# A two-layer graph network: ScalarE's edge norms in two groups of four, and TensorE's edge transposes behind the second product of the node update

## The chip, the cores and the metric

One core of a Trainium2 chip runs the whole kernel. The metric is the device time of one execution in microseconds. Before the change the median of three runs is 2338.21 us (2336.64 to 2338.73).

TensorE multiplies matrices and writes to PSUM, ScalarE and VectorE read PSUM and work on rows, GpSimd adds rows and issues gathers and scatters, SyncE issues most other DMAs. Each engine works through its own queue in the order in which the program issues instructions, and the engines meet through semaphores.

## The reference

There are 100000 nodes with 128 features and 25000 edges, sorted by destination. Data are f32. Two layers follow one another:

- Layer one: `h = relu(layernorm(x))`. For each edge a message is `relu([h[src], h[dst], edge_attr] @ msg_W1 + b) @ msg_W2 + b`, and the messages are summed by destination. For each node `u = relu([h, sum] @ upd_W1 + b)`, `updated = u @ upd_W2 + b`, and `x1 = x + layernorm(h + updated) * gamma + beta`.
- Layer two: `h = relu(layernorm(x1))`, messages from `[h[src], edge_attr]` through W1a and W1b, their mean by destination, `out = x1 + relu([h, mean, u0] @ W2a + b) @ W2b + b`, with one global row u0.

Most nodes receive no message; their sum is zero.

## The kernel before, in words

The kernel has two stages. The first runs over all nodes, 98 pairs of groups with 1024 nodes each (8 tiles of 128 rows), as if no node received a message, through both layers. Beside them it runs the 49 groups of 512 edges through layer one, with x gathered for both ends of each edge, and writes the true x1 rows of the destinations to a scratch table. The second stage repeats layer two for the 49 edge groups and scatters the rows over the output. The change lies in the first stage alone.

The first stage is a pipeline over steps `s`, written out by hand: each engine has one loop over `s`, and in it one block of code per job, with the number of the pair or edge group on which the job works at that step (`p = s + 1`, `p = s - 2`, `e = k` with `k = s // 2`, and so on). The order of the blocks is the order in the engine's queue. An edge group takes two steps: an even step (`even and edge(e)`) and the odd one after it. No planner moves anything.

TensorE's queue in an even step, by lines: transposes of xn into psT (the next pair, line 326 called at the head of the step), the edge update's second product into psV, the second-layer node product into psD with its bias rows (lines 350 and 353), the first update product of the node pair from hT into psU ("u product", line 427), the transposes of x1n into psT (line 433), then the transposes of the normalised x[src] and x[dst] rows of an edge group into psU ("edge transposes", lines 434 to 443), the second update product from uT into psD ("d product", line 459), and the two products of layer two, into psV and psU ("v1 product" and "v0 product", lines 469 and 474). The odd step is alike, with the edge message product into psV (line 408) at its head, behind the xn transposes, and the edge update's first product (lines 450 to 452) where the even step has the edge transposes.

ScalarE's queue in a step: norms of the node pair into xn (8 instructions, one a tile, line 531, called at the head), the relus that empty psV and psU into v1T and v0T (lines 569 and 571), one square root for a batch of row statistics (line 574), in odd steps the relu of the edge messages mT (line 581), the relu that empties psT into hT (line 589), norms into x1n (8 instructions, line 595), in even steps the edge norms of x[src] into xsn and of x[dst] into xdn (4 and 4, lines 601 and 604), the relu of psU into uT (line 610), that of psT into h1T (line 616), and in even steps that of psU into sdT (line 622).

The waits that matter: the edge transposes write psU, so they wait for xsn, for uT, which is read from psU, and in their second half for xdn. The d product waits for uT and for psD to be read out by VectorE (`N["out"]`). The v1 product waits for h1T, the v0 product for sdT, since it overwrites psU. The xn transposes of the next step wait for xn, and the edge message product of the odd step for sdT and for v1T, which is read from psV. ScalarE's sdT waits for the edge transposes.

VectorE computes the row statistics (line 672), their variances, reciprocal (line 689) and shift, the sum t of xn and the d product (line 835), the two halves of the output (line 819) and the segmented sums. GpSimd adds bias rows (line 941) and issues the gathers, and SyncE the loads and stores; none of their code is changed.

Of the kernel before, what the change touches and what calls it, by code (L numbers as in the profile page):

```python
# [12 lines left out]
TILES = 4  # L13
GROUP = TILES * P
PAIR_TILES = 2 * TILES
PAIR = 2 * GROUP
# [12 lines left out]
def build(nc, x, edge_attr_T, src_cols, dst_cols, next_cols, dst_rows, prev_rows,  # L29
# [16 lines left out]
    with ctx:  # L46
# [148 lines left out]
        def pair(p):  # L195
            return 0 <= p < NP

        def edge(e):
            return 0 <= e < EG
# [123 lines left out]
        def _(pe):  # L323
            def transposes(ps, src, n):
                for j in range(n):
                    last = pe.transpose(tile(ps, j), tile(src, j), ident[:, :])  # L326
                return last
# [13 lines left out]
            def rows_product(ps, parts, weights, first, n):  # L341
                for j in range(first, first + n):
                    for h, part in enumerate(parts):
                        last = pe.matmul(tile(ps, j), tile(part, j), weights[:, h, :], start=(h == 0),  # L344
                                         stop=(h == len(parts) - 1))
                return last
# [35 lines left out]
            for s in range(FIRST, END):  # L382
                k = s // 2
                even = s % 2 == 0
                p = s + 1
                if pair(p):
                    pe.wait_ge(N["xn"], p + 1)
                    if pair(p - 4):
                        pe.wait_ge(N["h1T"], p - 4 + 1)
                    transposes(psT, n_xn[p % 2], PAIR_TILES).then_inc(N["hT_ps"], 1)  # L390
                if s == -1:
                    pe.wait_ge(node_w_in, 32)
                    fold_first()
                e = k - 1
                if even and edge(e):
                    pe.wait_ge(A["uT"], e + 1)
                    if pair(s - 3):
                        pe.wait_ge(N["v1T"], s - 3 + 1)
                    rows_product(psV, [a_uT], upd_W2s, 0, TILES).then_inc(A["o_ps"], 1)
                e = k  # L400
                if not even and edge(e):
                    pe.wait_ge(A["sdT"], e + 1)
                    pe.wait_ge(a_attr_in[e % 2], landed(e, 2))
                    if pair(s - 3):
                        pe.wait_ge(N["v1T"], s - 3 + 1)
                    if e == 0:
                        pe.wait_ge(L["count"], 1)
                    product(psV_lo, msg_W1s, 0, [(0, a_sdT[:, 0:GROUP]), (1, a_sdT[:, GROUP:PAIR]), (2, a_attrT[e % 2][:, :])]
                            ).then_inc(A["m_ps"], 1)
                p = s - 3  # L410
                if pair(p):
                    if p == 0:
                        pe.wait_ge(bias_rows_in, 48)
                    pe.wait_ge(N["v0T"], p + 1)
                    pe.wait_ge(N["v1T"], p + 1)
                    if pair(p + 3):
                        pe.wait_ge(N["t"], p + 3 + 1)
                    else:
                        pe.wait_ge(N["out"], p - 1 + 1)
                    for half_ in range(2):  # L420
                        biased_rows_product(psD, [n_v0T[p % 2], n_v1T[p % 2]], W2bs, TILES * half_).then_inc(N["o_ps"], 1)
                p = s + 1
                if pair(p):
                    pe.wait_ge(N["hT"], p + 1)
                    if pair(p - 4):
                        pe.wait_ge(N["v0T"], p - 4 + 1)
                    pair_product(psU, upd_W1s, 0, 0, n_hT[p % 2]).then_inc(N["u_ps"], 1)
                p = s - 2
                if pair(p):
                    pe.wait_ge(N["x1n"], p + 1)  # L430
                    if pair(p + 3):
                        pe.wait_ge(N["hT"], p + 3 + 1)
                    transposes(psT, n_x1n[p % 2], PAIR_TILES).then_inc(N["h1T_ps"], 1)
                e = k
                if even and edge(e):
                    pe.wait_ge(A["xsn"], e + 1)
                    if pair(s + 1):
                        pe.wait_ge(N["uT"], s + 1 + 1)
                    if pair(s - 3):
                        pe.wait_ge(N["v0T"], s - 3 + 1)  # L440
                    transposes(psU[:, 0:GROUP], a_xsn, TILES)
                    pe.wait_ge(A["xdn"], e + 1)
                    transposes(psU[:, GROUP:PAIR], a_xdn[e % 2], TILES).then_inc(A["sd_ps"], 1)
                if not even and edge(e):
                    if e == 0:
                        pe.wait_ge(W["dve"], 3)
                        pe.wait_ge(W["rows_in"], 96)
                    pe.wait_ge(A["sum"], e + 1)
                    pe.wait_ge(a_counts_in, landed(e, 1, 2))
                    pe.matmul(psV_hi, msg_upd_rows[:, :], a_counts[:, :], start=True, stop=False)  # L450
                    pe.matmul(psV_hi, upd_W1s[:, 0, :], a_sdT[:, GROUP:PAIR], start=False, stop=False)  # L451
                    pe.matmul(psV_hi, msg_upd_W[:, 0, :], a_sum[e % 2][:, :], start=False, stop=True  # L452
                              ).then_inc(A["u_ps"], 1)
                p = s + 1
                if pair(p):
                    pe.wait_ge(N["uT"], p + 1)
                    if pair(p - 4):
                        pe.wait_ge(N["out"], p - 4 + 1)
                    rows_product(psD, [n_uT[p % 2]], upd_W2s, 0, PAIR_TILES).then_inc(N["d_ps"], 1)
                if s == -1:  # L460
                    fold_second()
                p = s - 2
                if pair(p):
                    pe.wait_ge(N["h1T"], p + 1)
                    if even and edge(k - 1):
                        pe.wait_ge(A["t"], k - 1 + 1)
                    if not even and edge(k):
                        pe.wait_ge(A["uT"], k + 1)
                    pair_product(psV, W2as, 0, 1, n_h1T[p % 2]).then_inc(N["v1_ps"], 1)
                    if even and edge(k):  # L470
                        pe.wait_ge(A["sdT"], k + 1)
                    if not even and pair(s + 1):
                        pe.wait_ge(N["uT"], s + 1 + 1)
                    pair_product(psU, W2as, 0, 0, n_h1T[p % 2]).then_inc(N["v0_ps"], 1)
# [43 lines left out]
        def _(act):  # L518
# [5 lines left out]
            def col(k):  # L524
                return cols[:, k:k + 1]

            def norm(b, first, n, dst, src, func=ACT.Relu):
                r = b % 2
                for j in range(n):
                    c = first + j  # L530
                    last = act.activation(tile(dst, j), tile(src, j), func,  # L531
                                          bias=an.shift[r][:, c:c + 1], scale=an.rstd[r][:, c:c + 1])
                return last
# [17 lines left out]
            for s in range(FIRST, END):  # L551
# [20 lines left out]
                if -2 <= s <= LAST_BATCH:  # L572
                    act.wait_ge(S["var"], s + 3)
                    act.activation(an.sd[s % 2][:, :], an.sumsq[s % 2][:, :], ACT.Sqrt, bias=eps[:, :], scale=1.0 / D
                                   ).then_inc(S["sd"], 1)
                e = k
                if not even and edge(e):
                    act.wait_ge(A["m_ps"], e + 1)
                    if edge(e - 1):
                        act.wait_ge(A["sum"], e - 1 + 1)  # L580
                    relu(a_mT[:, :], psV_lo, col(MSG_B1)).then_inc(A["mT"], 1)
# [9 lines left out]
                if pair(p):  # L591
# [1 line left out]
                    if pair(p - 2):  # L593
                        act.wait_ge(N["h1T_ps"], p - 2 + 1)
                    norm(p + 2, X1, PAIR_TILES, n_x1n[p % 2], n_x1[p % 4]).then_inc(N["x1n"], 1)
                e = k
                if even and edge(e):
                    act.wait_ge(S["norms"], 2 * e - 1 + 3)
                    if edge(e - 1):
                        act.wait_ge(A["sd_ps"], e - 1 + 1)  # L600
                    norm(2 * e - 1, XS, TILES, a_xsn, a_xs[e % 2]).then_inc(A["xsn"], 1)
                    if edge(e - 2):
                        act.wait_ge(A["t"], e - 2 + 1)
                    norm(2 * e - 1, XD, TILES, a_xdn[e % 2], a_xd[e % 4]).then_inc(A["xdn"], 1)
                p = s + 1
                if pair(p):
                    act.wait_ge(N["u_ps"], p + 1)
                    if pair(p - 2):
                        act.wait_ge(N["d_ps"], p - 2 + 1)
                    relu(n_uT[p % 2][:, :], psU[:, :], col(UPD_B1)).then_inc(N["uT"], 1)  # L610
                p = s - 2
                if pair(p):
                    act.wait_ge(N["h1T_ps"], p + 1)
# [458 lines left out]
```

## Time and profile before

| | |
|---|---|
| median of three runs | 2338.21 us |
| profiled execution | 2340.09 us |
| its span, first to last instruction | 2338.3 us |
| mean granted TensorE clock | 0.987 |
| busy share of TensorE, VectorE, GpSimd, ScalarE | 94%, 83%, 80%, 69% |

The busy shares are those of the whole span. The granted clock is in parts of the full one. In a time line a row is one group of like instructions that follow one another: its start, its duration from the first start to the last recorded end (so neighbouring rows overlap a little), and in brackets the idle time before it with what ended it.

### The profile page before, as it was taken

Reading aid. Unit: us, or ns where it says so; the run is one execution under the profiler, and the core shown is the slowest. Engines: PE = TensorE matmul, PEld = TensorE weight load, DVE = VectorE, ACT = ScalarE, POOL = GpSimd, SP = SyncE. Lnnn points to the kernel's source line nnn. Section 1 sums busy time; section 2 is a strip of 40 time slices with the busy share of each in tenths; the row PEclk is TensorE's granted clock in tenths of the full one; section 3 lists DMA queues with packets and bytes.
Section 4 is the critical chain, followed back from the end, with each engine's and each line's share of the span. In section 5 each row is a group of like instructions: output and inputs, shape, how many; then the busy total and the mean of one; then the engine's idle time right before and its main releaser. Section 6 shows DMA issues by size and latency. Waiting matters only on the chain.

```text
span 2338.3 us, 38040 instructions
## 1 busy us (share of the span) xinstructions
PE 2209.0 (94%) x11138; PEld 1446.2 (62%) x11138; DVE 1950.4 (83%) x7314; ACT 1607.0 (69%) x3092; POOL 1877.9 (80%) x1527
## 2 busy tenths in 40 slices
PE   3899999999999999999999999999968999999997
PEld 2566666666666666666666666666644555555554
DVE  7899999999999999999999999999847677677663
ACT  3688888888888888888888888888833433334332
POOL 5788888888888888888888888888627888888876
PEclk8999999999999999999999999999989999999999
DMA  5546555564655556465555646555444444444441
GB/s 147 142 135 175 165 157 159 163 182 142 175 164 157 159 164 183 140 175 163 157 159 163 183 139 176 163 158 150 126 132 125 140 132 132 134 140 132 133 132 55
DMA packets 185564, 351.16 MB, mean 150 GB/s; under 512 B 37833, under 2 KB 90839, under 8 KB 185358
## 3 DMA queue, kind: packets, MB, share of 16 engines
q1 hardware_dynamic: 131150, 245.61, 31.2%
q0 software_dynamic: 51744, 101.48, 19.9%
q8 instruction: 90, 1.47, 0.3%
q10 hardware_dynamic: 2464, 1.64, 0.2%
q14 instruction: 116, 0.95, 0.2%
HBM read 220.91 MB, written 129.25 MB: 150 GB/s over the span
## 4 chain that ended last, share of the span: by engine, by line
PE 81%; POOL 9%; issue 5%; DVE 2%; ACT 1%; DMA 1%; POOLq 0%; SPq 0%; ACTq 0%; DVEq 0%
PE psD L353 17%; PE psU L331 16%; PE psV L331 16%; PE psT L326 8%; PE psD L344 8%; POOL out L931 4%; POOL room L927 4%; PE psD L331 3%; PE psD L350 3%; PE psU L326 2%; PE psV L451 2%; PE psU L344 2%; PE psV L452 2%; PE psV L344 2%; PE psV L450 1%
## 5 line engine op out<-in xcount | busy, mean ns | idle before, releaser
L531 ACT ACTIVATE room<-room,an_shift,an_rstd 128x128 f32<-128x128 f32 x1568 | 623.1, 483 | 10.1 <-DVE an_shift L691 7.0
L672 DVE BATCH_NORM_STATS2 an_stats<-room 128x6 f32<-128x128 f32 x2352 | 481.4, 277 | 9.3 <-DMA room<-x 5.9
L353 PE MATMUL psD<-W2bs,room 128*128 128x128 f32 x3136 | 402.1, 281 | 0.0
L353 PEld LDWEIGHTS psD<-W2bs,room 128*128 128x128 f32 x3136 | 364.8, 191 | 44.4 <-issue 44.4
L931 POOL DMA_INDIRECT row_map_scratch<-edge_row,rowidx x196 | 294.2, 1501 | 59.7 <-issue 59.7
L326 PEld LDWEIGHTS psT<-ident,room 128*128 128x128 f32 x1960 | 230.4, 142 | 172.0 <-issue 163.4
L927 POOL DMA_INDIRECT src_row<-row_map_scratch,srcc x196 | 286.4, 1461 | 59.7 <-issue 59.7
L326 PE MATMUL psT<-ident,room 128*128 128x128 f32 x1960 | 256.3, 274 | 45.7 <-ACT room L531 25.1
L941 POOL TENSOR_TENSOR room<-room,free_b 128x1024 f32<-128x1024 f32 x98 | 232.2, 2369 | 38.1 <-DVE room L707 23.0
L521 ACT ACTIVATE room<-psT 128x1024 f32<-128x1024 f32 (+1 forms) x294 | 251.3, 873 | 11.2 <-PE psT L326 11.2
L927 POOL DMA_INDIRECT room<-x_scratch,src_row x196 | 197.0, 1005 | 75.8 <-issue 57.0
L931 POOL DMA_INDIRECT out<-room,rowidx x196 | 205.1, 1046 | 61.8 <-issue 52.6
L927 POOL DMA_INDIRECT a_room<-x,dstc x196 | 193.0, 985 | 61.7 <-issue 55.4
L927 POOL DMA_INDIRECT a_room<-x,srcc x196 | 193.2, 986 | 59.3 <-issue 59.2
L835 DVE TENSOR_TENSOR room<-room,psD 128x1024 f32<-128x1024 f32 x98 | 119.6, 1221 | 120.7 <-PE psD L344 120.7
L699 DVE SCALAR_TENSOR_TENSOR room<-room,an_mean,free_b 128x128 f32<-128x128 f32 x784 | 215.9, 346 | 1.7
L707 DVE SCALAR_TENSOR_TENSOR room<-room,an_rstd,free_b 128x128 f32<-128x128 f32 x784 | 213.7, 343 | 0.0
L522 ACT ACTIVATE room<-psV,cols 128x512 f32<-128x512 f32 x98 | 62.0, 684 | 214.6 <-PE psV L331 214.6
L344 PEld LDWEIGHTS psD<-upd_W2s,room 128*128 128x128 f32 x1568 | 189.9, 195 | 26.3 <-issue 23.5
L331 PE MATMUL psU<-room,upd_W1s 128*128 128x512 f32 x392 | 188.4, 604 | 13.9 <-ACT room L521 13.9
L344 PE MATMUL psD<-upd_W2s,room 128*128 128x128 f32 x1568 | 194.2, 278 | 1.2 <-ACT room L522 1.2
L331 PE MATMUL psV<-room,W2as 128*128 128x512 f32 x392 | 185.2, 595 | 3.1 <-ACT room L521 2.2
(118 smaller groups left out, 3943.9 us busy)
## 6 DMA issues: line engine op xcount, KB each, us to landing
room<-x SPq DMA_DIRECT2D x98, 512.0 KB
room<-x POOLq DMA_DIRECT2D x98, 512.0 KB, 6.3
x_scratch<-room SPq DMA_DIRECT2D x98, 512.0 KB, 3.4
out<-room SPq DMA_DIRECT2D x98, 512.0 KB, 4.2
a_room<-edge_attr_T SPq DMA_DIRECT2D x49, 256.0 KB, 3.5
a_same<-same_scratch SPq DMA_DIRECT2D x49, 256.0 KB, 3.2
x_scratch<-a_room SPq DMA_DIRECT2D x49, 256.0 KB, 4.6
room<-x_scratch SPq DMA_DIRECT2D x49, 256.0 KB, 3.0
```

The source lines that it names most:

```text
L326: last = pe.transpose(tile(ps, j), tile(src, j), ident[:, :])
L331: last = pe.matmul(ps, weights[:, row, h * P:(h + 1) * P], part, start=(k == 0), stop=(k == len(parts) - 1))
L344: last = pe.matmul(tile(ps, j), tile(part, j), weights[:, h, :], start=(h == 0), stop=(h == len(parts) - 1))
L353: last = pe.matmul(tile(ps, j), tile(part, j), weights[:, h, :], start=False, stop=(h == len(parts) - 1 and j == first + TILES - 1))
L521: return act.activation(out_, in_, ACT.Relu)
L531: last = act.activation(tile(dst, j), tile(src, j), func, bias=an.shift[r][:, c:c + 1], scale=an.rstd[r][:, c:c + 1])
L672: last = dve.bn_stats(norms.stats[b % 2][:, first + j, :], tile(src, j))
L699: last = dve.scalar_tensor_tensor(out=tile(t, j), in0=tile(t, j), scalar=an.mean[r][:, c:c + 1], in1=gamma_b, op0=ALU.subtract, op1=ALU.mult)
L707: last = dve.scalar_tensor_tensor(out=tile(dst, j), in0=tile(t, j), scalar=an.rstd[r][:, c:c + 1], in1=beta_b, op0=ALU.mult, op1=ALU.add)
L927: pool.indirect_dma_start(out=dst, out_offset=None, in_=table, in_offset=bass.IndirectOffsetOnAxis(ap=idx, axis=0)).then_inc(semaphore, 16)
L931: pool.indirect_dma_start(out=table, in_=src, in_offset=None, out_offset=bass.IndirectOffsetOnAxis(ap=idx, axis=0), bounds_check=n_nodes - ...
L941: return pool.tensor_tensor(tiles(t), tiles(t), row.unsqueeze(1).broadcast_to([P, n, P]), ALU.add)
```

## The change

ScalarE's edge norms, which stood together between the x1 norms and uT, are split. Those of x[src] go behind the square root, ahead of hT. Those of x[dst] go behind uT, ahead of h1T. On TensorE the edge transposes of the even step go behind the d product; the odd step's edge product keeps its place. Waits and counts are the same, each with its block.

```diff
--- before.py
+++ after.py
@@ -432,15 +432,6 @@
                         pe.wait_ge(N["hT"], p + 3 + 1)
                     transposes(psT, n_x1n[p % 2], PAIR_TILES).then_inc(N["h1T_ps"], 1)
                 e = k
-                if even and edge(e):
-                    pe.wait_ge(A["xsn"], e + 1)
-                    if pair(s + 1):
-                        pe.wait_ge(N["uT"], s + 1 + 1)
-                    if pair(s - 3):
-                        pe.wait_ge(N["v0T"], s - 3 + 1)
-                    transposes(psU[:, 0:GROUP], a_xsn, TILES)
-                    pe.wait_ge(A["xdn"], e + 1)
-                    transposes(psU[:, GROUP:PAIR], a_xdn[e % 2], TILES).then_inc(A["sd_ps"], 1)
                 if not even and edge(e):
                     if e == 0:
                         pe.wait_ge(W["dve"], 3)
@@ -457,6 +448,16 @@
                     if pair(p - 4):
                         pe.wait_ge(N["out"], p - 4 + 1)
                     rows_product(psD, [n_uT[p % 2]], upd_W2s, 0, PAIR_TILES).then_inc(N["d_ps"], 1)
+                e = k
+                if even and edge(e):
+                    pe.wait_ge(A["xsn"], e + 1)
+                    if pair(s + 1):
+                        pe.wait_ge(N["uT"], s + 1 + 1)
+                    if pair(s - 3):
+                        pe.wait_ge(N["v0T"], s - 3 + 1)
+                    transposes(psU[:, 0:GROUP], a_xsn, TILES)
+                    pe.wait_ge(A["xdn"], e + 1)
+                    transposes(psU[:, GROUP:PAIR], a_xdn[e % 2], TILES).then_inc(A["sd_ps"], 1)
                 if s == -1:
                     fold_second()
                 p = s - 2
@@ -574,6 +575,11 @@
                     act.activation(an.sd[s % 2][:, :], an.sumsq[s % 2][:, :], ACT.Sqrt, bias=eps[:, :], scale=1.0 / D
                                    ).then_inc(S["sd"], 1)
                 e = k
+                if even and edge(e):
+                    act.wait_ge(S["norms"], 2 * e - 1 + 3)
+                    if edge(e - 1):
+                        act.wait_ge(A["sd_ps"], e - 1 + 1)
+                    norm(2 * e - 1, XS, TILES, a_xsn, a_xs[e % 2]).then_inc(A["xsn"], 1)
                 if not even and edge(e):
                     act.wait_ge(A["m_ps"], e + 1)
                     if edge(e - 1):
@@ -593,21 +599,17 @@
                     if pair(p - 2):
                         act.wait_ge(N["h1T_ps"], p - 2 + 1)
                     norm(p + 2, X1, PAIR_TILES, n_x1n[p % 2], n_x1[p % 4]).then_inc(N["x1n"], 1)
-                e = k
-                if even and edge(e):
-                    act.wait_ge(S["norms"], 2 * e - 1 + 3)
-                    if edge(e - 1):
-                        act.wait_ge(A["sd_ps"], e - 1 + 1)
-                    norm(2 * e - 1, XS, TILES, a_xsn, a_xs[e % 2]).then_inc(A["xsn"], 1)
-                    if edge(e - 2):
-                        act.wait_ge(A["t"], e - 2 + 1)
-                    norm(2 * e - 1, XD, TILES, a_xdn[e % 2], a_xd[e % 4]).then_inc(A["xdn"], 1)
                 p = s + 1
                 if pair(p):
                     act.wait_ge(N["u_ps"], p + 1)
                     if pair(p - 2):
                         act.wait_ge(N["d_ps"], p - 2 + 1)
                     relu(n_uT[p % 2][:, :], psU[:, :], col(UPD_B1)).then_inc(N["uT"], 1)
+                e = k
+                if even and edge(e):
+                    if edge(e - 2):
+                        act.wait_ge(A["t"], e - 2 + 1)
+                    norm(2 * e - 1, XD, TILES, a_xdn[e % 2], a_xd[e % 4]).then_inc(A["xdn"], 1)
                 p = s - 2
                 if pair(p):
                     act.wait_ge(N["h1T_ps"], p + 1)
```

## Rows read from the trace of the kernel before

**Rows 1.** the head of the page: the span.

```profile
span 2338.3 us, 38040 instructions
```

**Rows 2.** two stretches: us, busy us of each engine (instructions), TensorE's granted clock, DMA.

```profile
60.00:100.00 40.00, 29.41 (x133) 19.95 (x132) 30.32 (x121) 25.49 (x52) 31.03 (x25) 0.87 0.44 116
...
400.00:434.10 34.10, 33.35 (x184) 22.85 (x183) 31.58 (x124) 28.32 (x55) 29.21 (x23) 1.00 0.58 164
```

**Rows 3.** waits: engine, line, releaser: us in total, times, longest.

```profile
PE psU L326 <- issue: 35.2, 47, 0.8
```

**Rows 4.** TensorE's time line (start, us, line, what, count, [idle]): steady edge transposes, first, last.

```profile
119.51 1.06 PE L326 MATMUL psU<-ident,a_room 128*128 128x128 f32 x8 [0.75 <-issue]
...
1687.43 1.07 PE L326 MATMUL psU<-ident,a_room 128*128 128x128 f32 x8 [0.57 <-issue]
```

**Rows 5.** TensorE's time line, an even step with edges and what follows.

```profile
831.72 1.88 PE L331 MATMUL psU<-room,upd_W1s 128*128 128x512 f32 x4
833.44 1.04 PE L326 MATMUL psT<-ident,room 128*128 128x128 f32 x8
835.22 1.06 PE L326 MATMUL psU<-ident,a_room 128*128 128x128 f32 x8 [0.75 <-issue]
836.12 1.95 PE L344 MATMUL psD<-upd_W2s,room 128*128 128x128 f32 x16
837.91 1.88 PE L331 MATMUL psV<-room,W2as 128*128 128x512 f32 x4
839.63 1.88 PE L331 MATMUL psU<-room,W2as 128*128 128x512 f32 x4
841.35 1.04 PE L326 MATMUL psT<-ident,room 128*128 128x128 f32 x8
842.22 1.88 PE L331 MATMUL psV<-room,msg_W1s 128*128 128x512 f32 x4
```

**Rows 6.** ScalarE's time line beside it; [idle before it <- releaser].

```profile
826.57 0.32 ACT L574 ACTIVATE an_sd<-an_sumsq,eps 128x36 f32<-128x36 f32 x1
826.78 1.01 ACT L521 ACTIVATE room<-psT 128x1024 f32<-128x1024 f32 x1
827.86 3.19 ACT L531 ACTIVATE room<-room,an_shift,an_rstd 128x128 f32<-128x128 f32 x8
830.95 3.18 ACT L531 ACTIVATE a_room<-a_room,an_shift,an_rstd 128x128 f32<-128x128 f32 x8
834.03 1.09 ACT L522 ACTIVATE room<-psU,cols 128x1024 f32<-128x1024 f32 x1
835.03 1.01 ACT L521 ACTIVATE room<-psT 128x1024 f32<-128x1024 f32 x1
836.32 1.03 ACT L521 ACTIVATE room<-psU 128x1024 f32<-128x1024 f32 x1 [0.29 <-PE psU L326]
837.24 3.17 ACT L531 ACTIVATE room<-room,an_shift,an_rstd 128x128 f32<-128x128 f32 x8
840.32 1.10 ACT L522 ACTIVATE room<-psV,b2a_full 128x1024 f32<-128x1024 f32 x1
841.55 1.12 ACT L522 ACTIVATE room<-psU,b2a_full 128x1024 f32<-128x1024 f32 x1
842.58 0.33 ACT L574 ACTIVATE an_sd<-an_sumsq,eps 128x36 f32<-128x36 f32 x1
845.00 0.69 ACT L522 ACTIVATE a_room<-psV,cols 128x512 f32<-128x512 f32 x1 [2.10 <-PE psV L331]
```

**Rows 7.** VectorE's time line beside it: out adds, t add, reciprocal.

```profile
832.54 1.29 DVE L819 TENSOR_TENSOR room<-psD,room 128x512 f32<-128x512 f32 x2
...
838.11 1.22 DVE L835 TENSOR_TENSOR room<-room,psD 128x1024 f32<-128x1024 f32 x1 [1.19 <-PE psD L344]
...
844.02 0.36 DVE L689 RECIPROCAL an_rstd<-an_sd 128x36 f32<-128x36 f32 x1
```

**Rows 8.** GpSimd's time line beside it: the add into xn.

```profile
834.76 2.38 POOL L941 TENSOR_TENSOR room<-room,free_b 128x1024 f32<-128x1024 f32 x1
```

## Prediction

> **What bounds the kernel now.** I read the page first, then the list of waits, then the time lines of TensorE, ScalarE, VectorE and GpSimd over the same two steps, and last a table of stretches. The profiled execution took 2340.09 us, its span is 2338.3 us [rows 1], so 1.8 us lie around it; the median of the runs is 2338.21 us. I work out differences in the span and add them to the median.
>
> TensorE sets the end. In a stretch of 34.1 us of the first stage it is busy 33.35 us, VectorE 31.58, GpSimd 29.21 and ScalarE 28.32 [rows 2]. Its one steady wait there is the one before the transposes of the edge rows into psU (line 326 over psU): 47 times, 35.2 us in all, 0.75 us each [rows 3]. The list names no engine as its releaser; the transposes begin 0.19 us after ScalarE has gone on from uT (below), so I read it as the wait for uT. The first and the last of these 47 transposes start at 119.51 and 1687.43 us [rows 4]; 46 periods between them make 34.085 us for a pair of steps, an even one with edges and an odd one. The second stage is not touched. So the question is what one such pair gains or loses.
>
> The time line of TensorE through an even step shows what the change moves [rows 5]: node u product 831.72, node x1 transposes 833.44, edge transposes 835.22, d product 836.12, v1 product 837.91, v0 product 839.63; then the odd step opens with the next node's x transposes at 841.35 and the edge message product at 842.22. From start to start these take 0.90 (edge transposes), 1.79 (d), 1.72, 1.72 and 0.87 us.
>
> ScalarE beside it [rows 6]: the square root 826.57, hT 826.78, the eight X1 norms 827.86, the eight edge norms 830.95, uT 834.03, h1T 835.03, sdT 836.32 (waited 0.29 us for the edge transposes), then the odd step's eight x norms 837.24, v1T 840.32, v0T 841.55. Start to start: an eight of norms 3.08 us, so a four 1.54; uT 1.00, sdT 0.92. Not shown without a wait behind them are hT, which I take like sdT (the same form, 0.92), and v1T, which I take like uT (1.00).
>
> Two lags: ScalarE starts 0.20 us after TensorE's next operation begins (836.12 to 836.32); TensorE starts 0.19 us after ScalarE's next instruction begins (835.03 to 835.22) [rows 5, 6].
>
> **The change part by part.** No instruction is added or removed; only places in two queues change. All times below are for the pair shown, as offsets in the old clock.
>
> *Norms of x[src] ahead of hT.* They go behind the square root: 826.78 to 828.32. hT then runs until 829.24, X1 until 832.33. The u product needs hT at 831.72 and the x1 transposes need X1 at 833.44, so both stay covered, by 2.3 and 0.9 us. Cost nothing here; without the cover it would be up to 1.54 us a pair. Their inputs were normalised a step earlier.
>
> *uT.* Before, uT started at 834.03 because ScalarE was still in the edge norms (no idle time in its row). The u product ends when its next operation starts, at 833.44, so uT could have started at 833.64. Now ScalarE is free at 832.33 and uT does start at 833.64: 0.39 us earlier. Its next instruction begins at 834.64 and TensorE goes on at 834.83.
>
> *What goes on is now the d product.* The old wait is not removed, it is handed over: the edge transposes waited for uT, because they overwrite psU, and d waits for uT because it reads it. The only work that covers uT is in both orders the x1 transposes. So TensorE's stall shrinks by 0.39 us, not by 0.75. d also needs psD emptied by VectorE's adds that start at 832.54 and last 1.29 us [rows 7]: done a microsecond ahead.
>
> *The second product ahead of the edge transposes.* d 834.83 to 836.62, edge transposes to 837.52, v1 to 839.24, v0 to 840.96. The x[dst] norms run 834.64 to 836.18, in time for the transposes. h1T follows until 837.18; with the lag 837.37, and v1 wants it at 837.52: cover 0.15 us only. v0 needs sdT, which ends about 838.64 plus lag, against 839.24.
>
> *What is late next.* sdT waits for the edge transposes, and these are now 1.79 us further back than uT. It starts at 837.72 instead of 836.32. It stands in ScalarE's queue ahead of the odd step's x norms, v1T and v0T. So the x norms run 838.64 to 841.72 (before 837.24 to 840.32), and v1T to 842.72. TensorE wants the x transposes at 840.96 and can start them at 841.72 + 0.19 = 841.91: a wait of 0.95 us where it had 0.84 us to spare (841.35 against 840.51). They end at 842.78; the message product needs v1T out of psV and starts at 842.91 instead of 842.22. That is +0.69 us for the pair: 0.39 saved against two new waits of 0.95 and 0.13. In one line: old order 835.22 + 0.90 + 1.79 + 1.72 + 1.72 + 0.87 = 842.22; new order 834.83 + 1.79 + 0.90 + 1.72 + 1.72 + 0.95 + 0.87 + 0.13 = 842.91.
>
> Behind that point nothing pays it back. In the odd step ScalarE waits 2.10 us for the message product before mT [rows 6] and so starts from TensorE again; every pair loses the same. An operation that ends a wait runs a little longer for its first weight load (transposes 0.90 behind the wait against 0.87), so I add 0.03 and take 0.72 us.
>
> *Other queues.* VectorE: d comes 1.3 us earlier (it used to wait 1.19 us for it at 838.11), and the gain is waited away at the odd step's d. Its reciprocal at 844.02 needs the square root behind v0T, which moves from 842.58 [rows 6] to about 843.7: nearly no slack left, but VectorE has 2.5 us of idle time a pair [rows 2, 7]. GpSimd: its add into the x[dst] rows waits for the edge transposes, now ready at 837.72, while its previous add ends at 837.14 [rows 8]: 0.6 us, inside its 4.9 us of idle or stretched time a pair. SP: the x load behind the x norms is issued 1.4 us later, for use two steps (34 us) later; a load's ring of four covers it. GpSimd's gather into the x[src] buffer waits for those norms, which are now earlier. No DMA is added.
>
> *Ends of the stage.* Of the 47 pairs the last has no next x norms: it saves 0.39. The first two pairs (before 119 us) run with waits of other kinds and a granted clock of 0.87 [rows 2]; there hT is waited for, so the x[src] norms may cost up to 1.54 us a step, and uT is freed of up to 1.54 to 3.08 us of norms. I bound the two together by -3.1 and +3.1 and take 0.
>
> Sum: 46 x 0.72 - 0.4 = +32.7 us; 2338.2 + 32.7 = **2370.9 us**, 1.4% slower. With 0.5 us a pair (the release of TensorE by norms faster than by a psU reading) it is +23, with 0.95 (both new waits with a full exposed weight load, and v1 late by its thin cover) +44; with the start's bounds 2358 to 2385.
>
> **Rivals.**
> *The gain stays and nothing is paid (faster).* Mechanism: the x norms of the odd step are done when TensorE comes to them, as now. It then keeps 0.39 us in 47 pairs, 18.3 us: 2319.9 us. For it: the odd step shows 0.84 us of spare time at the x transposes, and ScalarE is idle 17% of the stretch. Against: the idle time lies before sdT and mT, not between sdT and the x transposes. It decides at 0.95 us: sdT would have to start that much sooner than the edge transposes end. Chance 0.09.
> *Even.* The new wait is about 0.4 us and eats the gain: within 4.7 us of 2338. It needs ScalarE's lag to be half a microsecond shorter than both lags read. Chance 0.05.
> *The clock goes down.* A pair would now have three stalls of about 0.5, 0.95 and 0.13 us instead of one of 0.9. In the stretch 60 to 100 us, with busy TensorE 29.41 of 40 us, the granted clock was 0.87, a mixture of 1.2 and 2.4 GHz; between 400 and 434 us, with the old stall in it, 1.00 [rows 2]. At 0.87 the work of a pair, 34.09 less the stall (835.22 - 833.44 - 0.87 = 0.91) = 33.2 us, would become 38.1, +5.6 us a pair with the stalls, some 2600 us. Against: 0.5 us more idle time a pair leaves TensorE at 95%. Chance 0.02. The Trainium skill, in "TensorE: Matmul & The Clock Gate", section "A second HAM failure mode: psum-queue depth-cycling", tells of a kernel whose many short idles between groups of matmuls made the gate swing between its two levels; by that the time would be this rival's, and the stretch at 1.00 with a stall in every pair speaks against it.
> *Slower by more without the clock:* v1 waits for h1T and VectorE for the square root in the same pair; above 2385. Chance 0.04.
>
> **How the numbers follow.** The forecast has 0.80 (slower by 1.4%). Faster by over 0.2% (4.7 us, about what this kernel's measurement can tell from none): 0.09. Same: 0.05. Slower: 0.80 + 0.02 + 0.04 = 0.86. The range 2354 to 2386 holds the forecast with its bounds and leaves out the faster and even cases, the clock and the largest loss, 0.20.
>
> **What would show it.** Right: the period between edge transposes grows from 34.09 to 34.8 us; the wait before psU's transposes is gone, one of about 0.4 us stands before the d product, and a new one of some 0.9 us before the x transposes of odd steps, released by ScalarE's norms (line 531); ScalarE's uT waits for TensorE in even steps and sdT starts about 4 us behind uT instead of 2.3; the granted clock stays 1.00. Wrong: no wait before the x transposes, or the stall at d as long as the one it replaces, or a wait at v1.

## The result: slower by 1.5%

The changed kernel takes 2373.28 us (median of four runs, 2369.34 to 2376.55) against 2337.43 us before (four runs, 2336.21 to 2338.73). The ratio is 1.0153, with a 95% interval of 1.0138 to 1.0168: 35.9 us slower, where 32.7 were forecast. The profiled execution took 2376.55 us.

TensorE's time line through an even step of the changed kernel, the one that answers to [rows 5]; columns as there:

```profile
853.24 1.04 PE L326 MATMUL psT<-ident,room 128*128 128x128 f32 x8
854.61 2.05 PE L344 MATMUL psD<-upd_W2s,room 128*128 128x128 f32 x16 [0.34 <-ACT room L523]
856.50 1.04 PE L326 MATMUL psU<-ident,a_room 128*128 128x128 f32 x8
857.38 1.88 PE L331 MATMUL psV<-room,W2as 128*128 128x512 f32 x4
859.10 1.88 PE L331 MATMUL psU<-room,W2as 128*128 128x512 f32 x4
861.73 1.09 PE L326 MATMUL psT<-ident,room 128*128 128x128 f32 x8 [0.75 <-ACT room L532]
862.82 1.96 PE L331 MATMUL psV<-room,msg_W1s 128*128 128x512 f32 x4
864.61 1.02 PE L331 MATMUL psV<-a_room,msg_W1s 128*128 128x512 f32 x2
```

The x1 transposes begin at 853.24. The wait ahead of the edge transposes is gone, and the d product, which took their place, begins 1.37 us behind the x1 transposes (it was 1.78 for the edge transposes). The new wait stands ahead of the odd step's x transposes: 0.75 us by its row, and 861.73 - 859.10 - 1.72 = 0.91 us from start to start. The message product then begins 1.09 us behind those transposes instead of 0.87. From the x1 transposes to the message product it is 9.58 us; in [rows 5] it is 8.78 us.

ScalarE over the same time, which answers to [rows 6]:

```profile
846.59 1.64 ACT L532 ACTIVATE a_room<-a_room,an_shift,an_rstd 128x128 f32<-128x128 f32 x4
...
853.44 1.12 ACT L523 ACTIVATE room<-psU,cols 128x1024 f32<-128x1024 f32 x1 [1.24 <-PE psU L331]
854.46 1.63 ACT L532 ACTIVATE a_room<-a_room,an_shift,an_rstd 128x128 f32<-128x128 f32 x4
...
857.58 1.02 ACT L522 ACTIVATE room<-psU 128x1024 f32<-128x1024 f32 x1 [0.58 <-PE psU L326]
858.50 3.17 ACT L532 ACTIVATE room<-room,an_shift,an_rstd 128x128 f32<-128x128 f32 x8
861.57 1.10 ACT L523 ACTIVATE room<-psV,b2a_full 128x1024 f32<-128x1024 f32 x1
862.57 1.10 ACT L523 ACTIVATE room<-psU,b2a_full 128x1024 f32<-128x1024 f32 x1
```

The x[src] norms stand behind the square root (846.59), uT no longer follows straight on the norms but waits 1.24 us for the u product, and sdT begins 4.14 us behind uT (857.58 - 853.44) where it began 2.29 us behind it. The x norms and v1T follow sdT without a gap.

The waits of TensorE that answer to [rows 3], and the first and the last of its 47 steady edge transposes, which answer to [rows 4] (columns as there):

```profile
PE psT L326 <- ACT room L532: 63.2, 51, 20.6
...
PE psD L344 <- ACT room L523: 18.0, 49, 1.2
```

```profile
122.61 1.04 PE L326 MATMUL psU<-ident,a_room 128*128 128x128 f32 x8
...
1730.18 1.04 PE L326 MATMUL psU<-ident,a_room 128*128 128x128 f32 x8
```

Between 122.61 and 1730.18 lie 46 periods, 34.947 us each. Before it was 34.085: **+0.862 us a pair**, 39.7 us for 46.

What is left is outside the steady part. The second stage's first transposes and the end of the span stand thus, before and after:

```profile
1756.62 1.09 PE L326 MATMUL psT<-ident,room 128*128 128x128 f32 x4 [19.09 <-DVE room L898]
```

```profile
1797.49 1.09 PE L326 MATMUL psT<-ident,room 128*128 128x128 f32 x4 [19.04 <-DVE room L900]
```

The first stage is 40.9 us longer: 39.7 in the 46 periods, 1.6 ahead of them (the x1 transposes of the first steady pair begin at 119.35 instead of 117.73; the forecast had 0 ± 3.1 for the start), less 0.4 in the last pair. From there to the end of the span it is 581.7 us before (2338.3 - 1756.6) and 577.2 after (2374.7 - 1797.5). No line of that stage is changed; in the profile of before one of its rounds (products of line 331 into psU at 2288.25 and 2304.16) took 15.9 us where most take 11.2 to 11.9 (one in each profile takes 13.2 or more), and in the eight experiments below the stage took 576 to 579 us. So the difference of the two spans, 36.4 us, is 40.9 us of loss in the first stage less 4.5 us by which the second stage of the one profile before was long. Whether the medians hold such a round too can't be said, as each kernel was profiled once, in an execution above its median: 2340.09 us before, longer than any of its four runs, and 2376.55 us after, the longest of its four. So the figures for a pair come from one execution each, and the medians differ by 35.9 us.

### The profile page after: what moved, and what is told of

Read it like the earlier page. It is cut to its first block, busy times and chain, and to the rows that moved or that the text cites. A ratio compares the mean times of both kernels' runs of the same rounds, so it can differ in the third digit from the quotient of the medians.

```text
span 2374.7 us, 38040 instructions
## 1 busy us (share of the span) xinstructions
PE 2232.3 (94%) x11138; PEld 1444.6 (61%) x11138; DVE 1950.8 (82%) x7314; ACT 1599.3 (67%) x3092; POOL 1876.4 (79%) x1527
## 3 DMA queue, kind: packets, MB, share of 16 engines
q8 instruction: 90, 1.47, 0.3%
## 4 chain that ended last, share of the span: by engine, by line
PE 73%; ACT 10%; POOL 9%; issue 6%; DVE 1%; DMA 1%; POOLq 0%; SPq 0%; ACTq 0%; DVEq 0%
PE psD L353 16%; PE psV L331 13%; PE psU L331 13%; PE psD L344 8%; PE psT L326 7%; ACT room L532 7%; POOL out L933 4%; POOL room L929 4%; PE psD L331 3%; PE psD L350 3%; ACT room L523 3%; PE psV L442 2%; PE psU L326 2%; PE psV L443 2%; PE psV L344 2%
## 5 line engine op out<-in xcount | busy, mean ns | idle before, releaser
L929 POOL DMA_INDIRECT src_row<-row_map_scratch,srcc x196 | 302.0, 1541 | 59.7 <-issue 59.7
L933 POOL DMA_INDIRECT row_map_scratch<-edge_row,rowidx x196 | 271.3, 1384 | 59.7 <-issue 59.7
L943 POOL TENSOR_TENSOR room<-room,free_b 128x1024 f32<-128x1024 f32 x98 | 232.1, 2369 | 36.4 <-DVE room L709 25.0
L344 PE MATMUL psD<-upd_W2s,room 128*128 128x128 f32 x1568 | 199.5, 281 | 18.0 <-ACT room L523 18.0
L837 DVE TENSOR_TENSOR room<-room,psD 128x1024 f32<-128x1024 f32 x98 | 119.1, 1215 | 113.1 <-POOL room L943 101.4
L523 ACT ACTIVATE room<-psU,cols 128x1024 f32<-128x1024 f32 x98 | 109.3, 1116 | 145.4 <-PE psU L331 145.4
```

The source lines that it names most:

```text
L523: return act.activation(out_, in_, ACT.Relu, bias=bias)
L929: pool.indirect_dma_start(out=dst, out_offset=None, in_=table, in_offset=bass.IndirectOffsetOnAxis(ap=idx, axis=0)).then_inc(semaphore, 16)
L933: pool.indirect_dma_start(out=table, in_=src, in_offset=None, out_offset=bass.IndirectOffsetOnAxis(ap=idx, axis=0), bounds_check=n_nodes - ...
L943: return pool.tensor_tensor(tiles(t), tiles(t), row.unsqueeze(1).broadcast_to([P, n, P]), ALU.add)
```

## Experiments

Times are medians of four or more runs, ratios against the kernel before on the same chip, with 95% intervals. "Pair" is the period between edge transposes, from the trace.

**1. TensorE's half alone**

```
TensorE:  x1 transposes, [edge transposes,] d  ->  x1 transposes, d, edge transposes
ScalarE:  as before (8 edge norms, then uT)
```

> TensorE's half of the change alone: the d product stands ahead of the edge transposes, ScalarE's edge norms stay eight in a row ahead of uT. Theory (the loss comes from sdT: it waits for edge transposes that now stand behind d, and the next step's x norms and v1T queue behind sdT on ScalarE): d starts as late as the edge transposes did (1.78 us behind the end of the u product), so everything is 0.4 us later than in the changed kernel: +1.3 us a pair, some 2397 us. Rival (the loss comes from the x[dst] norms that now stand behind uT): no norms stand there, so no loss, about 2337 us.

2405.70 us, ratio 1.0300 (1.0281 to 1.0319): 69 us slower, and worse than the whole change. A pair takes 35.55 us ((1759.36 - 124.03) / 46). TensorE and ScalarE in one pair:

```profile
868.65 1.04 PE L326 MATMUL psT<-ident,room 128*128 128x128 f32 x8
870.73 2.05 PE L344 MATMUL psD<-upd_W2s,room 128*128 128x128 f32 x16 [1.04 <-ACT room L523]
...
877.84 1.09 PE L326 MATMUL psT<-ident,room 128*128 128x128 f32 x8 [0.75 <-ACT room L532]
```

```profile
863.41 3.19 ACT L532 ACTIVATE room<-room,an_shift,an_rstd 128x128 f32<-128x128 f32 x8 [0.40 <-DVE an_shift L692]
...
869.58 1.10 ACT L523 ACTIVATE room<-psU,cols 128x1024 f32<-128x1024 f32 x1
...
873.70 1.02 ACT L522 ACTIVATE room<-psU 128x1024 f32<-128x1024 f32 x1 [2.11 <-PE psU L326]
```

The rival is out: no norms stand behind uT, and the loss is there, with the same wait of 0.75 us ahead of the x transposes. ScalarE waits 2.11 us for the edge transposes before sdT, so it is not short of time. d begins 2.08 us behind the x1 transposes, 0.30 later than the 1.78 I reckoned with, since ScalarE's X1 norms waited 0.40 us for VectorE's shift. The trace shows where that comes from: GpSimd's add into the x[dst] rows waits 2.54 us for the late edge transposes (at 838.09), its add into xn ends only at 857.57, and VectorE's t of the odd step waits 2.17 us for it (at 857.67); from t to the shift it is 5.51 us here and before. A pair so loses 1.47 us (35.55 - 34.085) instead of 1.3, which is most of the 9 us above the expected time.

**2. ScalarE's half alone**

```
ScalarE:  x[src] norms behind the square root, x[dst] norms behind uT
TensorE:  as before (edge transposes, then d)
```

> ScalarE's half of the change alone: norms in two groups of four, TensorE in the old order. Theory: uT is 0.4 us earlier, but the second half of the edge transposes now stands on TensorE ahead of d and waits for the x[dst] norms, which end 1.5 us behind uT: +0.7 us a pair, some 2370 us, with the wait inside the transposes into psU and none ahead of the next x transposes. Rival (only TensorE's new order costs): the 0.39 us are kept, 2319 us.

2368.52 us, ratio 1.0141 (1.0121 to 1.0161), as the theory had it (2370).

```profile
849.68 0.63 PE L326 MATMUL psU<-ident,a_room 128*128 128x128 f32 x4 [0.38 <-issue]
851.17 0.66 PE L326 MATMUL psU<-ident,a_room 128*128 128x128 f32 x4 [0.86 <-ACT a_room L531]
```

```profile
PE psU L326 <- ACT a_room L531: 41.0, 49, 0.9
```

uT's wait falls to 0.38 us, and the second four of the transposes waits 0.86 us for the x[dst] norms. A pair takes 34.794 us ((1719.54 - 119.00) / 46), 0.71 more than before. So the loss is not TensorE's order alone: each half loses, each by a wait of its own. Together they lose 0.86 us a pair and not 1.47 + 0.71 = 2.18, for two reasons: with d in between, the x[dst] norms are in time (no wait of 0.86), and with the norms split, uT is earlier, so that d waits 0.34 us where it waits 1.04 in run 1.

**3. The gain without the loss**

```diff
-                e = k
-                if even and edge(e):            # x[src] norms ahead of uT
+                e = k + 1
+                if not even and edge(e):        # x[src] norms in the odd step before
                     ... norm(2 * e - 1, XS, ...)
+                e = k
+                if even and edge(e):
                     ... norm(2 * e - 1, XD, ...)
```

> The x[src] norms go into the odd step before, behind its X1 norms, where ScalarE waits 1.65 us for the u product; the x[dst] norms stay ahead of uT; TensorE in the old order. Theory: uT starts 0.39 us earlier in even steps, nothing else moves back: -0.39 us in 47 pairs, about 2319 us; the wait ahead of the edge transposes falls from 0.75 to about 0.36 us. Rival (the wait ahead of the edge transposes isn't ScalarE's lateness but TensorE's own): 2337 us.

2327.73 us, ratio 0.9964 (0.9952 to 0.9977): faster, by half of what the theory said. The wait ahead of the edge transposes falls as forecast, but not in all pairs:

```profile
860.47 1.06 PE L326 MATMUL psU<-ident,a_room 128*128 128x128 f32 x8 [0.38 <-issue]
...
1641.38 1.07 PE L326 MATMUL psU<-ident,a_room 128*128 128x128 f32 x8 [0.59 <-issue]
```

A pair takes 33.83 us ((1675.10 - 118.73) / 46), 0.25 less than before where 0.39 was expected. In the early pairs the wait is 0.38 us, late in the stage 0.59 (mean 0.45 over 47). Up to the 860.47 of the first row, a pair takes 33.715 us, 0.37 less than before: there the theory holds nearly whole. In the pairs after that it takes 33.94. Late in the stage ScalarE's X1 norms come late, because VectorE's t had waited for GpSimd's add into xn:

```profile
1629.82 1.22 DVE L837 TENSOR_TENSOR room<-room,psD 128x1024 f32<-128x1024 f32 x1 [2.04 <-POOL room L943]
```

```profile
1635.55 3.19 ACT L531 ACTIVATE room<-room,an_shift,an_rstd 128x128 f32<-128x128 f32 x8 [0.83 <-DVE an_shift L693]
```

So ScalarE's lateness was the first 0.39 us of the stall, and GpSimd stands right behind it. I had not seen that in the prediction, nor in this expectation.

**4. The same norms, TensorE in the new order**

```
ScalarE:  as in 3 (no norms behind uT)
TensorE:  as in the changed kernel (d, then edge transposes)
```

> The norms as in the run before (no norms behind uT), but TensorE in the new order, d ahead of the edge transposes. Theory: uT on time, d goes on at once, and still sdT has to wait for transposes behind d: the same +0.86 us a pair as in the changed kernel, 2373 to 2378 us, with the same wait ahead of the x transposes of odd steps. Rival (the x[dst] norms behind uT push h1T, sdT and the x norms back): nothing is behind uT now, so the time falls to about 2319 us.

2377.18 us, ratio 1.0174 (1.0157 to 1.0191). A pair takes 34.948 us ((1730.83 - 123.24) / 46), the same as in the changed kernel to 0.001 us.

```profile
854.09 1.12 ACT L523 ACTIVATE room<-psU,cols 128x1024 f32<-128x1024 f32 x1 [0.73 <-PE psU L331]
855.11 1.01 ACT L522 ACTIVATE room<-psT 128x1024 f32<-128x1024 f32 x1
858.22 1.02 ACT L522 ACTIVATE room<-psU 128x1024 f32<-128x1024 f32 x1 [2.10 <-PE psU L326]
```

h1T now runs straight behind uT, and then ScalarE waits 2.10 us for the edge transposes before sdT. The x[dst] norms, which the rival blames, are out of the way and nothing is won. What sets the loss is when TensorE makes the edge transposes, and what queues behind sdT.

**5. sdT on another engine**

```diff
 ... (the waits move with it)
-                    relu(a_sdT[:, :], psU[:, :]).then_inc(A["sdT"], 1)          # ScalarE
+                    dve.tensor_scalar(a_sdT[:, :], psU[:, :], 0.0, None, ALU.max).then_inc(A["sdT"], 1)   # VectorE, behind t
```

> The changed kernel, with sdT made by VectorE (a maximum with zero, behind t and ahead of t's statistics) instead of ScalarE. Theory (the x norms and v1T are late because they queue behind sdT on ScalarE): the wait of 0.75 us ahead of the x transposes of odd steps, released by ScalarE's norms, goes. The v0 product then waits some 0.5 us for VectorE's sdT, and VectorE gets 1.2 us of work more in a pair where it had 2.5 us to spare: between 2338 and 2360 us, at any rate clearly under 2373. Rival (the x norms are late by themselves, by TensorE's products or by statistics): the wait stays and the time is 2373 us or more.

2359.68 us, ratio 1.0095 (1.0078 to 1.0112), at the upper end of the range.

```profile
848.36 1.88 PE L331 MATMUL psV<-room,W2as 128*128 128x512 f32 x4
850.88 1.99 PE L331 MATMUL psU<-room,W2as 128*128 128x512 f32 x4 [0.65 <-DVE room L837]
852.70 1.04 PE L326 MATMUL psT<-ident,room 128*128 128x128 f32 x8
853.58 1.88 PE L331 MATMUL psV<-room,msg_W1s 128*128 128x512 f32 x4
```

```profile
PE psU L331 <- DVE room L837: 22.4, 37, 1.1
...
PE psD L344 <- DVE room L816: 8.9, 14, 0.9
```

The wait ahead of the x transposes is gone: they follow the v0 product after 1.82 us, with no idle time, and the message product follows after 0.88. So the x norms were late because of sdT in front of them. The rest of the loss has another place: v0 waits for VectorE's sdT 37 times, 22.4 us in all (0.65 in the pair shown), and d waits 14 times for psD, because VectorE is late. A pair takes 34.61 us ((1713.74 - 121.59) / 46), 0.53 more than before.

**6. Half the work between**

```
TensorE:  x1 transposes, 4 tiles of d, edge transposes, 4 tiles of d
ScalarE:  as in the changed kernel
```

> The changed kernel, with the edge transposes between the first four and the last four tiles of the d product in even steps. Theory (sdT is late by as much work as stands between uT and the edge transposes): sdT comes 0.9 us sooner, less 0.2 us for the x[dst] norms, which the second half of the transposes now meets; of the +0.86 us a pair some 0.1 us is left: 2335 to 2346 us. Rival (any order with d ahead costs the whole, as the norms behind uT are what is late): 2373 us.

2341.61 us (ten runs), ratio 1.0020 (1.0010 to 1.0029): 4.7 us slower. A pair takes 34.261 us ((1695.01 - 118.99) / 46): +0.18 where the whole d in front costs +0.86 and the old order 0.

```profile
842.12 1.88 PE L331 MATMUL psU<-room,W2as 128*128 128x512 f32 x4
843.90 1.09 PE L326 MATMUL psT<-ident,room 128*128 128x128 f32 x8
844.99 1.96 PE L331 MATMUL psV<-room,msg_W1s 128*128 128x512 f32 x4
```

The loss is not in proportion to the work put in front. sdT begins 3.65 us behind the x1 transposes (839.76 - 836.11), 0.69 sooner than in the changed kernel, and the wait ahead of the x transposes falls from 0.91 us to 0.06 (843.90 - 842.12 - 1.72). That fits a slack which pays for the first part of the delay; three orders alone don't show where it ends.

**7. An order that covers uT**

```diff
 even steps:
-    psD product (both halves), u product, x1 transposes, edge transposes, d
+    psD product (first half), u product, psD product (second half), x1 transposes, edge transposes, d
 ScalarE: x[src] norms as in 3; uT, then the x[dst] norms
```

> Another order, from the old one: the x[src] norms in the odd step before, uT ahead of the x[dst] norms, and in even steps the node u product between the two halves of the psD product, so that uT is covered by one half (2.3 us) beside the x1 transposes. Theory of TensorE and ScalarE alone: the whole stall of 0.91 us a pair goes, 2295 us. Rival, from the third run (there VectorE's t waited up to 2 us for GpSimd's add): GpSimd's round, stretched by VectorE, is the next bound at some 33.8 us a pair, and the time stays at 2312 to 2328 us, with VectorE waiting for GpSimd in most pairs.

2313.55 us, ratio 0.9898 (0.9882 to 0.9915): 23 us faster than the kernel before and 60 us faster than the changed one. The stall before the edge transposes is gone in all 47 pairs; in one of them:

```profile
849.75 1.04 PE L326 MATMUL psT<-ident,room 128*128 128x128 f32 x8
850.62 1.20 PE L326 MATMUL psU<-ident,a_room 128*128 128x128 f32 x8
```

The rival has the time right: not 2295, as TensorE and ScalarE alone would have it. The rival also expected VectorE to wait for GpSimd in most pairs, and that holds only for the second half of the stage. The first 22 pairs take 33.27 us each (118.67 to 850.62), the last 24 take 33.97 (to 1665.87), and there VectorE waits:

```profile
DVE room L841 <- POOL room L947: 68.3, 54, 2.2
```

45 of these 54 waits fall in the last 24 pairs.

**8. Less work on GpSimd**

```diff
-                    for j in range(TILES):
-                        gather(src_row[:, g, j:j + 1], row_map, srcc[:, g, j:j + 1], map_got[g % 4])
 ... (and the wait for these gathers)
 second stage:
-    gather(..., x1_table, src_row[:, g, j:j + 1], ...)
+    gather(..., x1_table, srcc[:, g, j:j + 1], ...)
```

> The seventh run's kernel without GpSimd's 196 gathers of the row map in the second half of the first stage; the second stage gathers the rows of the nodes themselves instead of the mapped ones (part of the work is left out). In the seventh run a pair took 33.27 us in the first half (edge transposes 118.67 to 850.62, 22 pairs) and 33.97 in the second (850.62 to 1665.87, 24 pairs), where VectorE's t waited for GpSimd's add 45 times. Theory (GpSimd's round holds the second half back): without the gathers the second half falls to 33.2 to 33.4 us a pair, VectorE's waits for GpSimd go, and the time falls by 14 to 18 us, to 2295 to 2300 us. Rival (something else holds it, ScalarE waiting for VectorE's own statistics): the second half stays at about 34.0 us a pair and the time within 4 us of 2313.6.

2293.99 us, ratio 0.9811 (0.9794 to 0.9827), 1 us below the expected range. The last 24 pairs take 33.14 us ((1646.45 - 850.99) / 24), and in them VectorE's t waits for TensorE and no more for GpSimd. This kernel leaves out work (the gather through the row map, so that the second stage reads other rows), so it is no version to keep. It is 42.5 us under the kernel before on the chip of that run's comparison, and TensorE's stall was worth 0.91 x 47 = 42.8; against run 7, on another chip, it gives 19.6 us (2313.55 - 2293.99) where 14 to 18 were expected. The last 24 pairs account for it (24 x 0.83 = 19.9), and VectorE's 45 waits for GpSimd in them are gone: that is what GpSimd had held back.

## Why the prediction was right, and where it was off

- **uT 0.39 us earlier, the stall handed to d.** Shown: d begins 1.37 us behind the x1 transposes, forecast 1.39. ScalarE's wait before uT is 1.24 us, forecast 1.31. Run 3, without the rest of the change, leaves 0.38 us of stall in its early pairs where the changed kernel has 0.34 ahead of d.
- **sdT late, and behind it the x norms and v1T.** Shown by runs 4 and 5 from both sides: with no norms behind uT the loss stays, with sdT off ScalarE the wait is gone. The wait ahead of the x transposes is 0.91 us from start to start, forecast 0.95.
- **The size: 0.72 us a pair forecast, 0.86 measured.** This term was too small by a sixth. Against the 0.69 that the rows gave without the 0.03 added for exposed loads: the d product behind its wait takes 1.89 us until the next operation begins, where I had 1.79 from [rows 5], in which nothing was waited for (+0.10). The message product waits 0.22 us, and I had 0.13 (+0.09): its lag behind v1T is 0.25 us (862.57 to 862.82) and not the 0.19 that I had read elsewhere, and the x transposes ahead of it came 0.03 sooner behind ScalarE's norms (861.57 to 861.73). Having waited, it takes 1.79 us until the next, not 1.72 (+0.07). The stall ahead of d, the edge transposes and the wait at the x transposes came out a little short (-0.02, -0.02, -0.04). That makes 0.87, and the periods say 0.862. The step that failed is the one that gave a single 0.03 to all three operations that now wait: by these rows a 16-instruction or 512-wide product that waits pays 0.07 to 0.10 each.
- **The total came out nearer than its parts.** 46 pairs of 0.86 make 39.7 us, against 33.1 forecast for them; the start of the stage costs 1.6 us more, where I had taken 0. By the spans the first stage is 40.9 us longer, not 32.7, and they differ by only 36.4 because the second stage took 4.5 us longer in the profile of before. That 2370.9 was forecast and the median is 2373.28, only 2.4 us more, is in part luck: the changed kernel's profiled execution, from which the 0.86 is read, lies 3.3 us above that median.
- **Other queues.** GpSimd's add into the x[dst] rows waits for the edge transposes: about 1.84 us in the early pairs (one below), three times the 0.6 us forecast, and about 0.54 in the 23 later ones (59.5 us in 48 waits); and VectorE's reciprocal waits 0.97 us for the square root. TensorE waits for neither, as forecast, but the slack that I gave GpSimd was misread. The 4.9 us of a pair in which its time line before shows it not busy are the gaps of 0.30 us between its DMA instructions, 16 a pair; in that pair it never idled. The rest of its round is stretched by DMA instructions that took 2.57 or 3.69 us where others take about 1.0 (the second fence here, from the trace of before). So GpSimd was nearer to binding than the prediction held, as runs 3 and 7 then showed. Not forecast either: what ends VectorE's wait before the odd step's t is GpSimd's add into xn, not the d product (70 waits of t for that add in all, 101.4 us; before there was none).

```profile
857.62 1.28 POOL L943 TENSOR_TENSOR a_room<-a_room,free_b 128x512 f32<-128x512 f32 x1 [1.84 <-PE psU L326]
```

```profile
847.28 3.69 POOL L931 DMA_INDIRECT row_map_scratch<-edge_row,rowidx  x1 [0.30 <-issue]
...
864.98 2.57 POOL L931 DMA_INDIRECT row_map_scratch<-edge_row,rowidx  x1 [0.30 <-issue]
```

```profile
863.92 0.38 DVE L691 RECIPROCAL an_rstd<-an_sd 128x36 f32<-128x36 f32 x1 [0.97 <-ACT an_sd L575]
...
877.21 1.22 DVE L837 TENSOR_TENSOR room<-room,psD 128x1024 f32<-128x1024 f32 x1 [2.18 <-POOL room L943]
```

- **The rivals.** The clock stayed at 1.00 in both 34.95 us stretches that I read (400 and 820 us on), with three stalls in each, so that rival is out; the Trainium skill's "TensorE: Matmul & The Clock Gate", section "A second HAM failure mode: psum-queue depth-cycling", tells of a kernel whose many short idles made the clock swing between its two levels; the trace here shows no such swing, with stalls of 0.34, 0.91 and 0.22 us in the pair shown. "Even" wanted a new wait of about 0.4 us, and it is 0.91; "slower by more" wanted a wait of v1 for h1T, and v1 begins 0.88 us behind the edge transposes, without one. "The gain stays" is the one that run 3 makes true, but in another order: the norms moved to where ScalarE is idle, and TensorE left alone.

## What to carry to other kernels

A relu that empties a PSUM tile is two things: the end of one wait and a place in its engine's queue. When a product is moved ahead of the operation that this relu waits for, follow what stands behind the relu in the queue until someone waits for it, and compare with the slack there (here 0.84 us against 1.79 us of added work). And an engine that is idle just ahead of a wait can be given work there, in another step if need be, without any change of order on the bound engine; run 3 does that, run 7 covers the wait itself, and then the next engine in line shows.

## What the runs showed of the hardware that I had not expected

Most of GpSimd's indirect DMA instructions take 0.94 to 1.06 us, but some take up to 4.6, while VectorE runs its rows of two-input instructions. From run 3:

```profile
1637.34 0.94 POOL L929 DMA_INDIRECT src_row<-row_map_scratch,srcc  x1 [0.30 <-issue]
1638.58 2.59 POOL L929 DMA_INDIRECT src_row<-row_map_scratch,srcc  x1 [0.30 <-issue]
```

```profile
1636.03 2.21 DVE L701 SCALAR_TENSOR_TENSOR room<-room,an_mean,free_b 128x128 f32<-128x128 f32 x8
1638.17 2.18 DVE L709 SCALAR_TENSOR_TENSOR room<-room,an_rstd,free_b 128x128 f32<-128x128 f32 x8
1640.27 1.28 DVE L821 TENSOR_TENSOR room<-psD,room 128x512 f32<-128x512 f32 x2
```

The long one lasts until 1641.17, 0.90 us (about what a short one takes) behind the end of VectorE's row at 1640.27, when VectorE begins its out add and reads PSUM. In the odd step before it the like happens behind VectorE's scan (3.97 us from 1619.60, ended 0.83 us after the next instruction began at 1622.74), though two-input instructions follow there again. This is no accident of one pair: between 119 and 1660 us all 84 of this run's indirect DMA instructions of over 1.4 us, however long, end 0.82 to 0.94 us behind one of these two points (the start of the out add, the start of the instruction behind the scan), and so do all 731 in the ten traces. So the traces tie the end of a long one to VectorE's place in the step. By that, and by the gaps between its DMA instructions, GpSimd could bind in run 7, though it counts as busy for only 29.2 of 34.1 us of a pair before; that the hold is what makes it bind was not tried alone. The Trainium skill, in "SBUF — State Buffer", section "Who interferes with whom", holds that a VectorE instruction with two SBUF inputs contends with a GpSimd instruction that reads SBUF, and that the order of issue decides which of them blocks. The gather at 1638.58 agrees (it takes its indices, srcc, from SBUF), though it was held over the rest of a row of instructions and not for one. The gather at 1637.34 doesn't: while the like instruction of 1636.03 ran, it took 0.94 us. What decides which of them are held was not tried.
